# A two-round graph kernel: where ring places are made, who converts the source numbers, and how two norms share their chunks

## What was changed

The ring places are made by VectorE among the set-up work, into a buffer of their own, instead of by GpSimd (L431 to L437) and VectorE (L1192, L1194) between the rounds. ScalarE converts the source numbers instead of GpSimd (L440). In the first norm the scales of chunk 0 are computed ahead of the others, and VectorE adds `x_sb` for the even chunks, GpSimd for the odd ones. In the second norm GpSimd multiplies the sums by their share, which VectorE did (L1153). GpSimd merges two chunks ahead in both.

```diff
+        place_bytes = sb("place_bytes", [1, NS], u8)
 # gpsimd
-            def final(rnd):
-                for c in range(CHUNKS + 1):
-                    if c < CHUNKS:
-                        pool.tensor_tensor(acc[:, chunk(c), 0, 0:C], acc[:, chunk(c), 0, 0:C], acc[:, chunk(c), 1, 0:C], ALU.add) \
-                            .then_inc(fin_merged[rnd], 1)
-                    if c >= 1 and rnd == 0:
-                        pool.wait_ge(fin_w[rnd], c)
-                        pool.tensor_tensor(x_sb[:, chunk(c - 1), :], x_sb[:, chunk(c - 1), :], work[:, (c - 1) % 2], ALU.add) \
-                            .then_inc(fin_x[rnd], 1)
+            def final0():
+                merge(0, 0)
+                merge(0, 1)
+                for c in range(CHUNKS):
+                    if c + 2 < CHUNKS:
+                        merge(0, c + 2)
+                    if c % 2 == 1:
+                        pool.wait_ge(fin_w[0], c + 1)
+                        pool.tensor_tensor(x_sb[:, chunk(c), :], x_sb[:, chunk(c), :], work[:, 1], ALU.add).then_inc(fin_x[0], 1)
+            def final1():
+                merge(1, 0)
+                merge(1, 1)
+                pool.wait_ge(fin_small[1], 6)
+                for c in range(CHUNKS):
+                    if c >= 2:
+                        pool.wait_ge(fin_x[1], c - 1)
+                    pool.wait_ge(fin_merged[1], c + 1)
+                    pool.tensor_tensor(work[:, c % 2], acc[:, chunk(c), 0, 0:C],
+                                       fin[:, 5, chunk(c)].rearrange("p (t o) -> p t o", o=1).to_broadcast([P, CT, C]),
+                                       ALU.mult).then_inc(fin_w[1], 1)
+                    if c + 2 < CHUNKS:
+                        merge(1, c + 2)
...
-                    pool.iota(step_row, [[1, NS]], base=0, channel_multiplier=0,
-                              allow_small_or_imprecise_dtypes=True).then_inc(steps_row, 1)
-                    pool.tensor_copy(src_rows[0:1, :], node_tile_row[:, 0:NS]).then_inc(steps_row, 1)
-                    pool.wait_ge(steps_row, 2)
-                    pool.tensor_tensor(step_row, step_row, src_rows[0:1, :], ALU.subtract).then_inc(steps_row, 1)
-                    pool.wait_ge(steps_row, 3)
-                    pool.tensor_copy(place_row[:, 0:NS], step_row).then_inc(steps_row, 1)
-                    pool.wait_ge(raw_in, 32)
-                    pool.wait_ge(raw_zero, 1)
-                    pool.tensor_copy(src_rows, src_raw.rearrange("p m e -> p (m e)")).then_inc(raw_turn, 1)
                     pool.wait_ge(added, NS)
-                    final(0)
+                    final0()
 # scalar, in the tail of the first round
             copy_updown(last_group())
+            act.wait_ge(raw_in, 32)
+            act.wait_ge(raw_zero, 1)
+            act.activation(src_rows, src_raw.rearrange("p m e -> p (m e)"), ACT.Copy).then_inc(raw_turn, 1)
             exp_shift(last_group(-1))
 # vector, set-up
             dve.tensor_scalar(node_tile_row[:, 0:NS], node_tile_wide, float(NT), None, ALU.min).then_inc(node_tiles_ready, 1)
+            dve.wait_ge(node_tiles_ready, 2)
+            dve.tensor_copy(node_tile_wide, edge_tile_row).then_inc(place_made, 1)
...
+            dve.tensor_scalar(node_tile_wide, node_tile_wide, RING * K - 1, None, ALU.bitwise_and).then_inc(place_made, 1)
+            dve.wait_ge(place_made, 2)
+            dve.tensor_copy(place_bytes[:, :], node_tile_wide).then_inc(place_made, 1)
+            dve.wait_ge(place_made, 3)
 # vector, the norms (scales0 and scales1 hold the operations of scales(rnd); scales0 over a part of the tiles)
+            def scale_sums0(c):
+                dve.wait_ge(fin_merged[0], c + 1)
+                if c >= 2:
+                    dve.wait_ge((fin_even, fin_x[0])[c % 2], c // 2)
+                dve.tensor_tensor(...).then_inc(fin_w[0], 1)
+            def add_x0(c):
+                dve.wait_ge(fin_w[0], c + 1)
+                dve.tensor_tensor(x_sb[:, chunk(c), :], x_sb[:, chunk(c), :], work[:, 0], ALU.add).then_inc(fin_even, 1)
+            def mix_x1(c):
+                dve.wait_ge(fin_w[1], c + 1)
+                for i in range(CT):
+                    xt = x_sb[:, c * CT + i, :]
+                    op = dve.scalar_tensor_tensor(out=xt, in0=xt, scalar=fin[:, 4, c * CT + i:c * CT + i + 1],
+                                                  in1=work[:, c % 2, i, :], op0=ALU.mult, op1=ALU.add)
+                op.then_inc(fin_x[1], 1)
+            # statistics(rnd, c) and factors(rnd, c): the bn_stats, bn_aggr and the two factor operations as before
+            def final0():
+                scales0(chunk(0), 0)
+                scale_sums0(0)
+                add_x0(0)
+                scales0(slice(CT, NT), 3)
+                for c in range(CHUNKS):
+                    if c + 1 < CHUNKS:
+                        scale_sums0(c + 1)
+                    statistics(0, c)
+                    if c % 2 == 1 and c + 1 < CHUNKS:
+                        add_x0(c + 1)
+                    if c >= 1:
+                        factors(0, c - 1)
+                factors(0, CHUNKS - 1)
+            def final1():
+                scales1()
+                for c in range(CHUNKS):
+                    mix_x1(c)
+                    statistics(1, c)
+                    if c >= 1:
+                        factors(1, c - 1)
+                factors(1, CHUNKS - 1)
-            dve.wait_ge(steps_row, 4)
-            dve.tensor_scalar(place_row[:, 0:NS], place_row[:, 0:NS], RING * K - 1, None, ALU.bitwise_and).then_inc(place_made, 1)
-            dve.wait_ge(place_made, 1)
-            dve.tensor_copy(place_bytes, place_row[:, 0:NS]).then_inc(place_made, 1)
             dve.memset(src_tile[:, NS:NS + 3 * K], 0).then_inc(src_turned, 1)
             dve.wait_ge(added, NS)
-            final(0)
+            final0()
```

More of the change, by code:

```diff
@@ L161, in graph_kernel @@
         src_tile = flat_hj[:, 2 * NS:3 * NS + 3 * K].bitcast(i32)
-        place_row = flat_hj[0:1, 3 * NS + 3 * K:3 * NS + 3 * K + NS // 2].bitcast(i16)
-        place_bytes = flat_hj[0:1, 3 * NS + 3 * K + NS // 2:3 * NS + 3 * K + NS // 2 + NS // 4].bitcast(u8)
-        step_row = flat_hj[0:1, 2 * NS:3 * NS]
         flat_S = S[:, :, :].rearrange("p k n -> p (k n)")
@@ L216, in graph_kernel @@
         msg_ready, sums_ps, added = sems("msg_ready sums_ps added")
-        raw_zero, raw_in, raw_turn, turned_ps, src_turned, steps_row, place_made = sems(
-            "raw_zero raw_in raw_turn turned_ps src_turned steps_row place_made")
+        raw_zero, raw_in, raw_turn, turned_ps, src_turned, place_made, fin_even = sems(
+            "raw_zero raw_in raw_turn turned_ps src_turned place_made fin_even")
         idx1_ready, local1_ready, S1_ready, sums1_ps, added1 = sems(
@@ L412, in _, with merge @@
                     .then_inc(table_in[m % TR], 16)
-            def final(rnd):
-                for c in range(CHUNKS + 1):
-                    if c < CHUNKS:
-                        pool.tensor_tensor(acc[:, chunk(c), 0, 0:C], acc[:, chunk(c), 0, 0:C], acc[:, chunk(c), 1, 0:C], ALU.add) \
-                            .then_inc(fin_merged[rnd], 1)
-                    if c >= 1 and rnd == 0:
-                        pool.wait_ge(fin_w[rnd], c)
-                        pool.tensor_tensor(x_sb[:, chunk(c - 1), :], x_sb[:, chunk(c - 1), :], work[:, (c - 1) % 2], ALU.add) \
-                            .then_inc(fin_x[rnd], 1)
+            def merge(rnd, c):
+                pool.tensor_tensor(acc[:, chunk(c), 0, 0:C], acc[:, chunk(c), 0, 0:C], acc[:, chunk(c), 1, 0:C], ALU.add) \
+                    .then_inc(fin_merged[rnd], 1)
+            def final0():
[20 more added lines that the diff above has]
+                        merge(1, c + 2)
             pool.wait_ge(hi_out, 16 * BLOCKS)
@@ L430, in _ @@
                     pool.memset(src_raw[:, SM - 1, :], 0).then_inc(raw_zero, 1)
-                    pool.iota(step_row, [[1, NS]], base=0, channel_multiplier=0,
-                              allow_small_or_imprecise_dtypes=True).then_inc(steps_row, 1)
-                    pool.tensor_copy(src_rows[0:1, :], node_tile_row[:, 0:NS]).then_inc(steps_row, 1)
-                    pool.wait_ge(steps_row, 2)
-                    pool.tensor_tensor(step_row, step_row, src_rows[0:1, :], ALU.subtract).then_inc(steps_row, 1)
-                    pool.wait_ge(steps_row, 3)
-                    pool.tensor_copy(place_row[:, 0:NS], step_row).then_inc(steps_row, 1)
-                    pool.wait_ge(raw_in, 32)
-                    pool.wait_ge(raw_zero, 1)
-                    pool.tensor_copy(src_rows, src_raw.rearrange("p m e -> p (m e)")).then_inc(raw_turn, 1)
                     pool.wait_ge(added, NS)
-                    final(0)
+                    final0()
                     pool.wait_ge(fin_merged[0], CHUNKS)
-                    pool.wait_ge(fin_small[0], 1)
+                    pool.wait_ge(fin_small[0], 4)
```

(85 more changed lines are left out.)

## The computation

```python
def layernorm(x):                      # over the 128 channels, eps 1e-5
    return (x - mean(x)) / sqrt(var(x) + eps)

# x: (6250, 128) fp32; src, dst: 206250 edges, sorted by dst
def attention(x, w1, w2, a, src, tgt):
    hi, hj = x[src] @ w1, x[tgt] @ w2
    e = leaky_relu(hi + hj, 0.3) * a
    logits = e.reshape(-1, 8, 16).sum(-1)
    exp = jnp.exp(logits - segment_max(logits, tgt)[tgt])
    attn = exp / segment_sum(exp, tgt)[tgt]
    return segment_sum(hi.reshape(-1, 8, 16) * attn[:, :, None], tgt).reshape(6250, 128)

def mean_of_neighbours(x, weights, src, tgt):
    enhanced = segment_sum(x[src] * weights[:, None], tgt)
    counts = maximum(segment_sum(weights, tgt), 1e-8)
    mask = (counts > 1e-8)[:, None]
    return x * (1 - 0.3 * mask) + enhanced / counts[:, None] * (0.3 * mask)

x = layernorm(x + attention(x, w1, w2, a, src, dst))
x = layernorm(x + mean_of_neighbours(x, edge_weight, src, dst))
```

## Where the time went without the edit

| | before |
|---|---|
| median of 3 runs | 4397.74 us |
| the profiled execution: time / span | 4402.49 us / 4400.7 us |
| busy: GpSimd / VectorE / TensorE / ScalarE | 3235.5 / 2655.2 / 2557.9 / 1240.6 us |
| chain that ended last: GpSimd L456 (gathers) | 51% |
| chain: issue / TensorE / VectorE | 30% / 7% / 5% |
| mean granted TensorE clock | 0.735 |

### One profiled run, no edit

One profiled execution on the slowest core, in us unless ns is written; L12 is line 12 of the kernel. 1 busy time (PEld: TensorE's weight loads), 2 busy tenths in 40 slices (PEclk: granted clock), 3 DMA queues, 4 the chain that ended last, 5 costly groups with the idle time before them and its releaser, 6 DMA issues.

```text
span 4400.7 us, 83185 instructions
## 1 busy us (share of the span) xinstructions
PE 2557.9 (58%) x14510; PEld 2224.3 (51%) x14511; DVE 2655.2 (60%) x8968; ACT 1240.6 (28%) x3322; POOL 3235.5 (74%) x3332
## 2 busy tenths in 40 slices
PE   6877777777777777777734444444444444444443
PEld 5766666666666666666623333333333333333332
DVE  4877777777777777777774444444444444444447
ACT  4655555555555555555520000000000000000001
POOL 6777777777777777777757777777777777777772
PEclk8999999999999999999955555555555555555555
DMA  7222222222222222222212222222222222222221
GB/s 152 65 58 59 58 58 59 58 59 59 58 58 59 59 58 58 59 58 58 58 43 53 53 53 53 53 53 53 53 53 53 53 53 53 53 53 53 53 53 35
DMA packets 204566, 253.14 MB, mean 58 GB/s; under 512 B 103345, under 2 KB 150450, under 8 KB 204258
## 3 DMA queue, kind: packets, MB, share of 16 engines
q0 software_dynamic: 105664, 224.28, 21.8%
q1 hardware_dynamic: 98594, 26.20, 2.8%
HBM read 238.61 MB, written 14.02 MB: 57 GB/s over the span
## 4 chain that ended last, share of the span: by engine, by line
POOL 51%; issue 30%; PE 7%; DVE 5%; DMA 4%; DVEq 1%; ACT 1%; POOLq 1%; SPq 0%; ACTq 0%
POOL rows L456 51%; DMA rows<-x_rows,idx_g 3%; PE psP L685 3%; PE psP L618 2%; DMA rows<-hi_rows,idx_g 1%; PE psU L565 1%; PE psU L569 1%; DVE acc L1036 1%; ACT x_sb L809 1%; DVE rows L1025 0%; DVE weighted L921 0%; DVE x_sb L1168 0%; DVE logits L929 0%; POOLq L453 0%; DVEq L1036 0%
## 5 line engine op out<-in xcount | busy, mean ns | idle before, releaser
L456 POOL DMA_INDIRECT rows<-hi_rows,idx_g x1664 | 1616.1, 971 | 511.3 <-issue 493.8
L456 POOL DMA_INDIRECT rows<-x_rows,idx_g x1612 | 1525.8, 947 | 498.8 <-issue 476.6
L685 PE MATMUL psP<-rows,S 128*128 x3328 | 870.3, 442 | 1239.9 <-DMA rows<-x_rows,idx_g 996.1
L1036 DVE TENSOR_TENSOR acc<-acc,psP 128x136 f32 (+1 forms) x3328 | 911.9, 287 | 1051.6 <-PE psP L685 956.3
L685 PEld LDWEIGHTS psP<-rows,S 128*128 128x128 f32 x3328 | 746.3, 329 | 1363.8 <-issue 1363.4
L565 PE MATMUL psU<-rows,ident 128*128 128x272 f32 x1664 | 495.2, 421 | 391.8 <-DMA rows<-hi_rows,idx_g 369.6
L804 ACT ACTIVATE rstd<-mv,eps_col 128x7 f32<-128x7 f32 x14 | 4.2, 301 | 2115.4 <-DVE mv L1181 2115.4
L618 PE MATMUL psP<-rows,S 128*128 128x136 f32 x3328 | 516.5, 296 | 101.5 <-DVE acc L1036 96.9
L724 ACT ACTIVATE S<-neg_iota,neg_local_g 128x128 f32<-128x128 f32 x1680 | 531.5, 386 | 127.3 <-DVE neg_local_g L898 118.9
L565 PEld LDWEIGHTS psU<-rows,ident 128*128 128x128 f32 x1664 | 292.9, 196 | 501.6 <-DMA rows<-hi_rows,idx_g 302.2
L1211 DVE TENSOR_SCALAR S<-neg_iota,neg_local_g,weight_g 128x128 f32<-128x128 f32 x1680 | 510.8, 349 | 58.2 <-DVE weight_g L1222 51.1
(11 more groups left out here) (159 smaller groups left out, 1555.6 us busy)
## 6 DMA issues: line engine op xcount, KB each, us to landing
rows<-hi_rows,idx_g POOLq DMA_INDIRECT x1664
rows<-x_rows,idx_g POOLq DMA_INDIRECT x1612, 2.5
starts<-starts_flat SPq DMA_DIRECT2D x832, 8.0 KB
starts<-starts_flat SPq DMA_DIRECT2D x832, 0.1 KB
through<-through_flat SPq DMA_DIRECT2D x208, 0.5 KB
hi_rows<-rows SPq DMA_DIRECT2D x12, 272.0 KB, 4.3
x_rows<-x_sb SPq DMA_DIRECT2D x7, 448.0 KB, 3.0
out<-x_sb SPq DMA_DIRECT2D x6, 448.0 KB
```

Source lines behind the costliest of these rows:

```text
L456: pool.indirect_dma_start(rows[:, slot(G) + k, 0:width], None, table, bass.IndirectOffsetOnAxis(ap=idx_g[:, slot(G) // K, k:k + 1], axis=0)) \
L685: mm = pe.matmul(psP[i][:, e * 256:e * 256 + W1], S[:, slot(G) + k, :], rows[:, ds(place_of[k], 1), 0:W1], start=True, stop=True)
L1036: dve.tensor_tensor(at, at, psP[k // 2 % 2][:, k % 2 * 256:k % 2 * 256 + width], ALU.add).then_inc(done, 1)
```

## On the chip

The changed kernel takes 4393.06 us, the median of 22 runs (4390.02 to 4397.03), beside 4399.4 us for the kernel before, also in 22 runs. The forecast was 11.4 us less; the time lies inside the stated range, 0.4 us from its upper end.

The account below looks back on a forecast made before the run. The prediction took nearly the whole span as bound by GpSimd issuing gathers, which the change leaves alone. Its terms, 5.4 + 3.5 + 2.5 = 11.4 us less, gave 4386.5 us, 8 times in 10 between 4380.5 and 4393.5 us.

Parts of the forecast that it names:

- The gather loops stay as they are, and set-up costs about nothing: Gather loops and set-up: gathers left alone; VectorE waits for projections, so three small operations there cost about nothing.
- The tail of the first round, 5.4 us: Between last gather and first merge: with GpSimd quiet, two rescales and a message multiply give back 5.4 us.
- The first norm, 3.5 us net: Norm between the rounds: place operations (3.3 us) and four GpSimd operations go, VectorE gains adds; 3.5 us less net.
- The second norm, 2.5 us: Norm after round 2: VectorE saves about 1 us per step, added GpSimd operations hold its mixes; 2.5 us less net.
- The route to the other side: Second norm: nearly each of fourteen GpSimd operations stalls VectorE 2.06 us, first norm gains nothing; 4407 us; slower by over 0.2%: 0.04.

## Review

### Why the forecast had the direction right and the size too large

The change makes the kernel faster by 6.5 us (ratio 0.9985, interval 0.9979 to 0.9992), and two parts of it do that. GpSimd takes the multiply of the second norm: with this part alone the kernel took 4.7 us less (4390.9 beside 4395.6 us). And GpSimd no longer works beside VectorE in the tail of the first round, between the last gather and the first merge: with its operations put back there, and all else changed, only 3.1 us less were left (4392.5 beside 4395.6 us). The forecast was 11.4 us less, as 5.4 + 3.5 + 2.5; its sum gives 4386.3 us, and the 4386.5 us beside it are 0.2 us off.

- *The gather loops stay as they are, and set-up costs about nothing.* That set-up is free was wrong. VectorE did have time for the three place operations, but they hold up two of GpSimd's gathers, which took 1.48 and 1.98 us instead of 1.28 and 0.95, and GpSimd has no slack: its first gather of round 1 came at 57.33 us instead of 56.12 us. The same three operations added to the kernel before gave the same delay, 1.2 us, in the trace. The Trainium skill says in SBUF — State Buffer, under Who interferes with whom, that a cast or tensor_scalar in a two-port mode and GpSimd exclude each other over a shared pair of ports, for the whole instruction, and that descriptor generation for GpSimd's DMAs can be starved by VectorE. The trace fits this, with 1.98 us for the gather beside a tensor_scalar and a cast; in which mode they ran no run shows. The step looked at VectorE's slack and not at GpSimd's.
- *The tail of the first round, 5.4 us.* Right in mechanism, and in size as far as the traces go. The rescale that ran beside GpSimd's subtraction fell from 3.90 to 0.42 us, the smaller one from 1.53 to 0.17 us. From the last gather to the first merge five traces with GpSimd's operations took 43.4 to 46.3 us (mean 44.5) and five without took 37.4 to 39.7 us (mean 38.9): 5.6 us. ScalarE's conversion took 1.57 us, in its gap, as forecast.
- *The first norm, 3.5 us net.* This term failed: the first norm took 53.39 us before and 53.37 us after. Two parts of it were wrong. The two place operations, 3.3 us of the chain, overlapped time in which VectorE waits for GpSimd's merges anyway: with them taken out and the old division kept, the first norm took 51.7 us, so they were worth 1.7 us, and 1.3 us under the new division (54.7 against 53.4 us). And the new division costs 1.6 us rather than gaining: with the old one put back into the changed kernel the first norm fell from 53.4 to 51.7 us. The loss is at the head: from the first merge to ScalarE's first normalisation it takes 22.2 us, 20.4 us with the old division, while from there to the next round's first gather it is 31.2 against 31.3 us. At the head GpSimd merges four chunks back to back for 9.03 us. The first two operations of VectorE there are held under either division (2.09 and 1.98 us, and 2.44 and 2.12 us); what the longer burst adds is that the multiply and the add behind them are held too, 2.36 and 2.85 us instead of 1.09 us each. With the later merges held back these two were at 1.09 us again, the operation behind them went from 0.50 to 2.38 us, and the norm took 52.25 us, so this explains 1.1 of the 1.6 us; the other 0.5 us is not taken apart. The same section of the Trainium skill says that of a GpSimd instruction that reads SBUF and a VectorE instruction with two inputs there the one issued later waits for the other; the trace agrees, since the two-input operation of 56 columns starts 0.07 us after a merge of 2.1 us and takes as long as it. The forecast did say that part of the 3.3 us would be lost in waits for merges, but took the loss for small, and counted four GpSimd operations less as a gain in the steps that ScalarE paces; from the first normalisation on the norm is 0.5 us shorter than before.
- *The second norm, 2.5 us.* The sign was right, the size half: 60.33 us before, 55.35 us after, and with this part alone the kernel took 4390.9 us beside 4395.6 us (ratio 0.9990, interval 0.9981 to 0.9999). The 1 us less in a step was right: steps of 5.2 us became 4.2 us, but for one of 5.65 us in which a merge holds a factor operation (1.60 instead of 0.17 us). The forecast feared that twice as many GpSimd operations would hold VectorE's 49 mixes. They do so in the first two chunks only (6.87 and 3.51 us, before 5.54 and 1.92 us). Afterwards GpSimd's multiply waits for a chunk's mixes by its own semaphore and falls into the statistics, which it does not hold up; and a multiply is 1.69 us, not the 2.1 us of a merge. What it left out is the head: before, seven merges in one run of 16.09 us held VectorE's first two multiplies, 5.75 us together, and up to the first normalisation the norm is now 2.3 us shorter.
- *The route to the other side,* that nearly each GpSimd operation of the second norm stalls VectorE, did not come: the mixes' sum rose by 2.9 us, while 11.2 us of multiplies left VectorE. Its price of 15 us is not that of the fourteen operations it names, for fourteen times 2.06 us is 28.8 us; it is near that of the seven added ones, 14.4 us.

With the measured terms the sum is 5.6 + 0 + 5.0 - 1.2 = 9.4 us less, and the runs show 6.5 us (and 6.9 us in the repetition). In the traces the missing 2.5 to 3 us lie in the back-to-back gathers of the two rounds: 3.8 + 0.1 us longer in the first pair of traces, 1.9 + 1.6 us in the second. That they come from the change is not shown: the first round's stream varied from 2114.2 to 2129.9 us over ten traces. There are two readings. One is that the new set-up operations lengthen the stream. The kernel with new set-up and quiet tail but both norms as before fits it, with 3.9 us less and a stream of 2128.5 us. Against it, the set-up operations alone cost 1.6 us, with the shortest stream; but that median is uncertain by some 4 us either way, and its trace was of its fastest execution. The other is that the missing part goes with the quiet tail. Set against the sum of their stretches, the medians of all five runs with the quiet tail show 2.2 to 3.9 us too little gain, and those of the three edited kernels that keep GpSimd's operations there miss theirs by 0.3 to 0.6 us. This pattern favours the second reading, but each median has the same uncertainty, and no run shows a cause. It stays open, and with it how much of the 5.6 us of the tail reaches the end.

That the time fell inside the range is in part luck: the second norm gave 2.5 us more than forecast, against 3.5 us in the first norm, 1.2 us at set-up and some 3 us that no term had. The chance given to a gain of over 0.2%, 0.68, leaned on the 3.5 us of the first norm. The trace of the kernel before could have made this term smaller, for there GpSimd's first two merges run until 2233.69 us, 1.9 us beyond the end of the place operations.

### What to carry to other kernels

When work moves off the chain, look at what else runs in its new place, on the other engine: three idle-time operations of VectorE cost 1.2 us because they held up two gathers of GpSimd, which had no slack. VectorE time that overlaps a run of GpSimd operations is not worth its length; what its removal frees was 1.3 to 1.7 us of 3.3 us here. GpSimd work beside VectorE paid where it fell into operations that it does not hold, such as the statistics, and cost most as a burst in front of a chain of dependent operations.

### What the runs showed of the hardware

- A tensor_tensor or tensor_scalar of VectorE with 56 columns took as long as the GpSimd operation that it met, 2.0 to 2.1 us; the reciprocal (0.50 us for 56 columns), the statistics (1.45 us for seven) and the aggregate (0.58 us for seven) ran beside GpSimd's merges without being held.
- GpSimd's memset of 128x6800 elements (5.76 us) held neither the factor operations (0.17 us) nor the multiply (1.09 us) that ran beside it, while its adds held the factor operation (1.58 us).
- GpSimd multiplied 128x896 elements by a broadcast column in 1.69 us, and added two tiles of that size in 2.09 us.
- The same stream of 1664 back-to-back gathers took 2114.2 to 2129.9 us over ten traces, and on one chip traces lay up to 7 us apart, so a difference of a few us cannot be read from one pair of spans. The norms repeated to 0.2 us; the tail of the first round spread over some 3 us.
